# Where sixteen gated states are summed: TensorE alone, or GpSimd in pairs and TensorE after it

### What is the reference?

```python
def step(h, xs):
    dt, b_t, c_t, u_t = xs
    dA = jnp.exp(dt[..., None] * A)
    dB = dt[..., None] * b_t[:, None, :]
    h = dA * h + dB * u_t[..., None]
    y_t = jnp.sum(h * c_t[:, None, :], axis=-1)
    return (h, y_t)
...
return y + u * D_skip[None, None, :]
```

### What was edited?

GpSimd waits for the gates of two neighbouring states and adds the odd one into the even one's buffer in place. TensorE sums one tile per pair, eight per batch in place of sixteen, after that addition. `hC` has three buffers: 0 and 2 for the even states of alternating pairs, 1 for every odd state. The odd gate waits until GpSimd has added the pair before; the even gate waits until TensorE has summed the pair before last. ScalarE's copy waits for eight sums per batch.

```diff
--- before.py
+++ after.py
@@ -117,7 +117,7 @@
         dA = eb("dA", [P, 2, KC, LP])
         dBu = eb("dBu", [P, 3, KC, LP])
         hst = eb("hst", [P, 2, KC, LP])
-        hC = eb("hC", [P, 2, KC, LP])
+        hC = eb("hC", [P, 3, KC, LP])
         yS = eb("yS", [P, KC, LP])
         early.close()
 
@@ -290,6 +290,7 @@
         dve_dBu = sem("dve_dBu")
         dve_scan = sem("dve_scan")
         dve_hC = sem("dve_hC")
+        pool_pair = sem("pool_pair")
         pe_y = sem("pe_y")
         act_ys = sem("act_ys")
         pe_yt = sem("pe_yt")
@@ -681,9 +682,11 @@
                 m.then_inc(pe_pv, 1)
 
             def add_state(b, n):
-                k = NS * b + n
-                pe.wait_ge(dve_hC, k + 1)
-                state = hC[:, k % 2, :, :].rearrange("p c t -> p (c t)")
+                if n % 2 == 0:
+                    return
+                m = (NS * b + n) // 2
+                pe.wait_ge(pool_pair, m + 1)
+                state = hC[:, 2 * (m % 2), :, :].rearrange("p c t -> p (c t)")
                 for lo, hi in pieces(0, KC * LP):
                     m = nc.tensor.matmul(tail[:, lo:hi], ident[:, :], state[:, lo:hi], start=False, stop=(n == NS - 1),
                                          skip_group_check=True)
@@ -1115,7 +1118,7 @@
                                      ACT.Copy).then_inc(act_vt, 1)
 
             def take_y(b):
-                act.wait_ge(pe_y, NS * (b + 1))
+                act.wait_ge(pe_y, NS // 2 * (b + 1))
                 nc.scalar.activation(yS[:, :, :].rearrange("p c t -> p (c t)"), tail[:, 0:KC * LP], ACT.Copy).then_inc(act_ys, 1)
 
             def front(mb, nb):
@@ -1352,6 +1355,10 @@
             pool.wait_ge(pool_init, 5)
             nc.gpsimd.memset(Vh[:, :, :, HD:HD + 1].rearrange("p j h o -> p (j h) o"), 1.0).then_inc(pool_init, 1)
 
+            for m in range(NB * NS // 2):
+                pool.wait_ge(dve_hC, 2 * m + 2)
+                nc.gpsimd.tensor_tensor(hC[:, 2 * (m % 2), :, :], hC[:, 2 * (m % 2), :, :], hC[:, 1, :, :], ALU.add).then_inc(pool_pair, 1)
+
             pool.wait_ge(late_in, 16 * N_LATE)
             pool.wait_ge(ln_stats, 1)
             nc.gpsimd.tensor_copy(xa[:, :, D:DW].rearrange("p g o -> p (g o)"), home[:, :]).then_inc(pool_home, 1)
@@ -1468,9 +1475,12 @@
             def output_gate(b, n):
                 k = NS * b + n
                 dve.wait_ge(dve_scan, k + 1)
-                if k >= 2:
-                    dve.wait_ge(pe_y, k - 1)
-                nc.vector.tensor_tensor(hC[:, k % 2, :, :], hst[:, k % 2, :, :], bc[:, k % SLOTS, 1:2, :].to_broadcast([P, KC, LP]),
+                m = k // 2
+                if k % 2 and m:
+                    dve.wait_ge(pool_pair, m)
+                if k % 2 == 0 and m >= 2:
+                    dve.wait_ge(pe_y, m - 1)
+                nc.vector.tensor_tensor(hC[:, 1 if k % 2 else 2 * (m % 2), :, :], hst[:, k % 2, :, :], bc[:, k % SLOTS, 1:2, :].to_broadcast([P, KC, LP]),
                                         ALU.mult).then_inc(dve_hC, 1)
 
             def values(b):
```

### Where does the old version spend its time?

The page is one execution under the profiler, slowest core; times in us unless marked ns, Lnnn a source line. Parts: engine busy times, 40 slices in busy tenths (PEclk is TensorE's granted clock), DMA queues, the critical chain, the costliest instruction groups (busy, mean ns, idle before and its releaser), DMA issues. The chain is left out here.

```text
span 1301.5 us, 14300 instructions
## 1 busy us (share of the span) xinstructions
PE 1001.5 (77%) x4596; PEld 515.4 (40%) x4597; DVE 784.2 (60%) x1379; ACT 444.7 (34%) x809; POOL 163.7 (13%) x200
## 2 busy tenths in 40 slices
PE   7999888888888898886566634999719989638990
PEld 2323332343323433334222522666516657524440
DVE  3611579976899768994699340222245676862325
ACT  1155226632366333662322411333212332212220
POOL 1000000000000000000000023222200020254661
PEclk8889798998999999998588656999959999868996
DMA  2099312301023020330332662211164000208967
GB/s 94 1 281 274 111 76 75 124 26 72 22 93 129 3 77 1 114 110 1 111 115 75 266 283 68 66 47 54 35 237 185 1 14 9 78 8 298 398 255 238
DMA packets 70458, 147.13 MB, mean 113 GB/s; under 512 B 10794, under 2 KB 55037, under 8 KB 66432
## 3 DMA queue, kind: packets, MB, share of 16 engines
q1 hardware_dynamic: 62912, 138.67, 30.9%
q0 software_dynamic: 7488, 7.70, 1.8%
HBM read 115.45 MB, written 43.69 MB: 122 GB/s over the span
## 5 line engine op out<-in xcount | busy, mean ns | idle before, releaser
L688 PE MATMUL ps<-hC,ident 128*128 128x512 f32 (+1 forms) x384 | 159.6, 557 | 68.1 <-DVE hC L1473 68.0
L1414 DVE TENSOR_REDUCE mxn<-ps 128x2 f32<-128x1024 f32 x128 | 151.4, 1221 | 71.5 <-PE ps L578 70.9
L1465 DVE TENSOR_TENSOR_SCAN hst<-dA,dBu 128x1180 f32<-128x1180 f32 x64 | 166.9, 2607 | 0.5
L1106 ACT ACTIVATE Ph<-ps 128x1024 f32<-128x1024 f32 x128 | 124.1, 1022 | 98.9 <-PE ps L666 98.9
L688 PEld LDWEIGHTS ps<-hC,ident 128*128 128x128 f32 x384 | 73.6, 205 | 181.9 <-DVE hC L1473 110.5
L578 PE MATMUL ps<-Kh,Qh 32*128 32x512 f32 x512 | 111.4, 685 | 16.2 <-DVE mxn L1414 13.8
L666 PE MATMUL ps<-Qh,Kh 32*128 32x512 f32 x512 | 92.6, 692 | 5.0 <-ACT Ph L1106 4.7
L1357 POOL COPY xa<-home 128x20 f32<-128x20 f32 x1 | 0.2, 217 | 723.5 <-DMA home<-in_home 723.5
L1456 DVE TENSOR_TENSOR dBu<-dtu,bc 128x1180 f32<-128x1180 f32 x64 | 87.8, 1377 | 0.0
L1473 DVE TENSOR_TENSOR hC<-hst,bc 128x1180 f32<-128x1180 f32 x64 | 86.9, 1361 | 0.1
L556 PE MATMUL ps<-xT,wqk 128*128 128x512 f32 x128 | 71.1, 688 | 6.2 <-DMA wqk<-in_wqk 5.3
(11 more groups left out here) (243 smaller groups left out, 1402.5 us busy)
## 6 DMA issues: line engine op xcount, KB each, us to landing
bc<-bc_dram SPq DMA_DIRECT2D x64, 590.0 KB, 3.8
ring<-in_we SPq DMA_DIRECT2D x16, 2048.0 KB, 15.6
W<-in_w SPq DMA_DIRECT2D x14, 1024.0 KB, 17.7
xs_dram<-zeros SPq DMA_DIRECT2D x1, 8224.0 KB, 47.8
xg<-xs_dram SPq DMA_DIRECT2D x16, 514.0 KB, 10.5
yg<-ys_dram SPq DMA_DIRECT2D x12, 640.0 KB, 8.1
ys_dram<-zeros SPq DMA_DIRECT2D x1, 5120.0 KB, 51.3
xs_dram<-zeros SPq DMA_DIRECT2D x1, 4112.0 KB, 20.0
```

The costliest lines, as they stand in the source:

```text
L688: m = nc.tensor.matmul(tail[:, lo:hi], ident[:, :], state[:, lo:hi], start=False, stop=(n == NS - 1), skip_group_check=True)
L1106: nc.scalar.activation(Ph[:, n % 2, 2 * g:2 * g + 2, :], ps[:, 2 * g:2 * g + 2, :], ACT.Exp, scale=float(HD) ** -0.5).then_inc(act_p, 1)
L1414: nc.vector.tensor_reduce(slots32(mxn[:, hg % 2, i, :])[:, 2 * g:2 * g + 2, HD], ps[:, 2 * g:2 * g + 2, :], AX.X, ALU.max, negate=True).th ...
L1465: nc.vector.tensor_tensor_scan(hst[:, k % 2, :, :].rearrange("p c t -> p (c t)"), dA[:, k % 2, :, :].rearrange("p c t -> p (c t)"), dBu[:, ...
```

### How long did it take before?

| | before |
|---|---|
| time, median of 3 runs | 1296.95 us |
| profiled execution, its own time | 1303.73 us |
| profiled execution, span | 1301.5 us |
| TensorE busy (matmuls) | 1001.5 us, 77% |
| VectorE busy | 784.2 us, 60% |
| ScalarE busy | 444.7 us, 34% |
| GpSimd busy | 163.7 us, 13% |
| mean granted TensorE clock | 0.874 of full speed |

### Did it help?

New time over old: 1.0629, so slower.

| | before | after |
|---|---|---|
| time, median | 1296.11 us (10 runs) | 1377.15 us (10 runs, 1370.84 to 1383.77) |
| ratio to before | | 1.0629, 95% interval 1.0602 to 1.0657 |
| profiled execution, span | 1301.5 us | 1383.7 us |
| VectorE busy | 784.2 us | 850.0 us |
| TensorE busy (matmuls) | 1001.5 us | 994.9 us |

A forecast was written before the change was run, and what follows sets the result against it. VectorE was taken as the limit in the states' stretches: 1,297 + 80 (VectorE standing still for GpSimd's additions) + 2 (last addition) = 1,379 us, with 1,325 to 1,405 holding it 8 times in 10.

The forecast's parts named there:

- What bounds the kernel: In the four recurrence stretches VectorE is the limit: drive 1,377 ns, scan 2,607 ns, gate 1,361 ns, almost back to back.
- halving its sums: In the states' stretches about 80 of 159.6 us of TensorE's summing matmuls go, counted as 0 because TensorE waits there.
- The size of an addition: Each added GpSimd addition of 128x1180 takes 2 to 3 us, taken as 2.5, from a memset's 0.88 ns an element.
- 32 x 2.5 = 80 us: Cost of VectorE standing still during all 32 GpSimd additions, 2.5 us each, in the states' stretches.
- VectorE stands still: VectorE's drives, scans and gates, which read two SBUF tensors, stop while GpSimd's addition reads: 80 us; no row showed it.
- No semaphore holds VectorE: Between odd gates lie two drives, two scans and a gate, 9.3 us, so no semaphore makes VectorE wait.
- Behind the states: In the last batch the final matmuls come after the last addition: plus 2 us there.
- The other side: Both engines read side by side, or GpSimd alone waits within its 9.3 us: 1,296 us; chance of within 1% 0.09.

### Why was the prediction right?

**Main cause.** The slowdown of 81 us (1296.11 to 1377.15) is for the most part VectorE standing still while GpSimd adds. Seven additions in each of four batches met VectorE's scans and gates, and each cost VectorE about 2.48 us: 28 x 2.48 = 69 us. An addition of the same length put beside the unchanged kernel, feeding nothing, made it 73 us slower (62 to 80); fills by GpSimd of about the same length, which read nothing, made it 2.5 us slower, with an interval from nothing to 7 us.

**What bounds the kernel.** The prediction said that VectorE's chain of drive, scan and gate sets the pace in the states' stretches, that TensorE waits there, and that halving its sums is worth nothing. This held. With the additions cut to one element, the halved sums took 57 us off TensorE's matmuls, and the time was 1299.95 us against 1297.01.

**The size of an addition.** The prediction took 2.5 us, from a memset's 0.88 ns an element for two inputs and an output. Alone it took 2.67 us, and the stop was 2.48. The term of 32 x 2.5 = 80 us for VectorE's standing still had its first factor too large: four of the 32 additions, the last of each batch, fall after the last gate, where VectorE waits for TensorE or scales attention's values, with one SBUF input; two such instructions took 1.22 us with the addition beside them and without. So the term is 69 us.

**VectorE stands still.** That VectorE does not go on while GpSimd reads was an assumption without a row behind it, and is what the runs showed: scans of 5.09 us beside additions, of 2.61 us beside 88.2 us of fills in all. The fills neither read nor add, and no run separates the two. The Trainium skill, page "SBUF — State Buffer", section "Who interferes with whom", says that a VectorE instruction with two SBUF inputs contends with a GpSimd instruction that reads SBUF and not with one that only writes it. The runs agree with it.

**No semaphore holds VectorE.** The prediction expected this, since two drives, two scans and a gate (9.3 us) lie between two odd gates. No gate waited for GpSimd or TensorE, but the step left out the way through TensorE to other waits of VectorE. TensorE does scores and sums in one order; a sum released late delays the scores, ScalarE's exponentials, the decays behind them, and the end of attention. With everything of the change but GpSimd's reads the kernel was 26 us slower than before; with GpSimd's part cut to 0.1 us it was not measurably slower. In the changed kernel less of this shows: VectorE's waits for decays are 2.8 us there and 7.1 us in the run without reads.

**Behind the states.** From the last gate of a batch to the next batch's first drive, and after the fourth batch to the next layer's first load, the times grew by 3.7, 5.5, -0.9 and 3.9 us, 12 in all, where the prediction had 2 us for the last batch alone. For the last one the measure is 3.9: the addition of 2.67 us stands in the chain, and the six matmuls behind it took 3.89 us at a mean granted clock of 0.57, against 2.25 us at 1.00 where GpSimd's part was cut to 0.1 us. That the first two grew is not shown to be GpSimd's length: with its part cut to 0.1 us they were already 5.3 and 3.8 us longer than before, and the third 4.1 us shorter. TensorE's matmuls in the first two took 2.8 and 3.8 us longer in the changed kernel, at a granted clock of 0.93 and 0.88 in place of 0.95. Whether the clock alone makes them longer stays open.

**The total.** 80 + 2 was forecast, 69 + 12 is what the traces show; the forecast of 1,379 us lies 2 us from the measured 1,377 because the term for standing still was 11 us too large and the one for what follows the states 10 us too small. That nearness is partly luck.

**The other side.** The prediction said 1,296 us if both engines could read side by side. The whole chain with fills in place of the reads took 1325.20 us, so that way would hardly have ended at no change: the chain alone made it 26 us slower, with GpSimd's part at 2.87 us where the addition alone has 2.67.

### What carries over to other kernels?

That GpSimd is idle does not make work moved to it free. Where VectorE is the limit and runs instructions with two SBUF inputs, price each GpSimd addition of SBUF tiles at nearly its own length on VectorE (2.48 us for 2.67 here), and look for the stop in longer busy times, not in idle ones. Before halving an engine's work, look at whether it waits; 57 us fewer matmuls brought nothing here. A new stage in front of work that an engine does in program order also delays all that the engine does behind it: 2.87 us of fills in each pair's chain cost 26 us here, 0.1 us cost nothing measurable.

### What did the runs show of the hardware?

- An addition of GpSimd with both inputs in the same tile took 2.15 us for 128x1180, with two different tiles 2.67 us; 128x590 of one tile took 1.17 us.
- GpSimd's writes did not hold VectorE: beside 96 fills, 88.2 us in all, the mean scan stayed at 2,608 ns.
- Which instruction is held varies. Mostly GpSimd's addition ends 2.55 us after the drive in progress, as if it began there, and the scan behind that drive is held. In the first pair of three of the four batches the scan went ahead of the addition, which had been issued 1.12 us earlier, and the gate behind it was held (timeline of the kernel after):

```profile
212.86 6.20 POOL L1360 TENSOR_TENSOR hC<-hC 128x1180 f32<-128x1180 f32 x1 [207.97 <-DVE hC L1483]
213.98 2.61 DVE L1472 TENSOR_TENSOR_SCAN hst<-dA,dBu 128x1180 f32<-128x1180 f32 x1
216.51 3.79 DVE L1483 TENSOR_TENSOR hC<-hst,bc 128x1180 f32<-128x1180 f32 x1
```

The stop of the gate is 2.43 us, so the price is the same. Why the order differs there was not tried.

- Where a scan of the kernel after had to wait 1.35 us for its decay, it was held only 1.08 us more (3.68 in place of 2.60 us): a stop and a wait that fall together are paid once.
